# A vision-transformer block: the position table is added by VectorE, the second part is embedded group by group, and four weight tiles get their low halves from accumulating DMAs

### What does this kernel compute?

```python
patches = _patchify(x, PATCH)
proj = jnp.einsum('bnf,df->bnd', patches, W) + b
cls = jnp.broadcast_to(cls_token, (B, 1, cls_token.shape[-1]))
h = jnp.concatenate([cls, proj], axis=1) + pos_enc
h = h + attn(_layernorm(h), wq, wk, wv, wo)      # rotary q and k, softmax
h = h + moe(_layernorm(h), gate_w, w_gate, w_up, w_down, A1, B1, A3, B3, A2, B2)
```

### What was edited?

VectorE adds the table to a group in PSUM and writes the residual to SBUF (`add_places`); statistics and norm read that copy; ScalarE's copies to the residual (`keep_resid`) and the table matmuls of TensorE are gone. The constants with the table are part of `front`, and are loaded behind the six embedding pieces instead of after the second. Part 1 is embedded with all pieces of one group after another where the load allows it. The low halves of weight tiles 3, 4, 5 and 6 lose VectorE's subtractions (their `tile_lo` calls go, which the diff below leaves out) and are made by ScalarE, which writes the negated high half (the raw tile scaled by -1 and rounded), and by a DMA that GpSimd issues, which reads the raw tile from HBM again and adds it. TensorE begins with 5 filler matmuls on zeros instead of 9.

```diff
-WARM_UP = 9
+WARM_UP = 5
+DMA_LOW = (3, 4, 5, 6)
...
@@ SyncE
                 sp.dma_start(front_sb[:, at], front[:, at]).then_inc(ld_front[k], 16)
-                if k == 1:
-                    sp.dma_start(cst1[:], const1).then_inc(ld_const1, 16)
+            sp.dma_start(cst1[:], front[:, KX * FRONT:]).then_inc(ld_const1, 16)
@@ GpSimd
+            def tile_low(t):
+                pool.wait_ge(t_neg[t], 1)
+                nc.gpsimd.dma_start(ffn_lo[t][:], ffn_w[:, t, :], accum_op=ALU.add).then_inc(t_lo[t], 16)
...
             inv_std("b0", 0, GROUPS[0])
+            tile_low(3)
+            tile_low(4)
             inv_std("a1", 0, GROUPS[1])
             for n in range(NS - 1):
                 if n == 2:
+                    tile_low(5)
                     rotated_queries(1)
+                elif n == 3:
+                    tile_low(6)
@@ ScalarE
+            def tile_negated(t):
+                act.wait_ge(t_hi[t], 1)
+                nc.scalar.activation(ffn_lo[t][:], ffn_raw[t][:], ACT.Copy, scale=-1.0).then_inc(t_neg[t], 1)
...
-            for t in range(2, 7):
-                tile_hi(t)
+            tile_hi(2)
+            tile_hi(3)
+            tile_negated(3)
+            tile_hi(4)
+            tile_hi(5)
             xT_hi_part("b0")
...
             act_hi_part(0)
-            tile_hi(7)
+            tile_negated(4)
             silu(1, 0)
...
             silu(2, 0)
-            keep_resid(1, 2)
-            keep_resid(1, 3)
             xT_hi_part("a1")
             mix_hi_part(0)
             silu(2, 1)
             act_hi_part(1)
-            keep_resid(1, 0)
-            keep_resid(1, 1)
             scale_resid(0)
             act_hi_part(2)
             mix_hi_part(1)
+            tile_negated(5)
+            tile_hi(6)
             for n in range(3, NS):
                 silu(n, 0)
+                if n == 3:
+                    tile_negated(6)
                 mix_hi_part(n - 1)
@@ VectorE
+            def add_places(h, g):
+                r = group_rows(h, g)
+                dve.wait_ge(s_table, 1)
+                dve.wait_ge(tok_mm[h], g + 1 if h == 0 else (g // 2 + 1) * 2)
+                nc.vector.tensor_tensor(resid[h][0:r, g, :], tok_psum(h, g), table[0:r, :], ALU.add).then_inc(resid_ready[h], 1)
...
             for g in range(GROUPS[0]):
+                add_places(0, g)
+                if g:
+                    shift_of(0, g - 1, g)
                 embedded_stats(0, g)
...
-            tile_lo(2, (2,))
+            add_places(1, 0)
+            embedded_stats(1, 0)
             xT_lo_part("b0")
-            tile_lo(3, (0,))
+            add_places(1, 1)
+            embedded_stats(1, 1)
...
             gated(0, 1)
+            act_lo_part(0)
+            add_places(1, 2)
             embedded_stats(1, 2)
+            add_places(1, 3)
             embedded_stats(1, 3)
             for g in range(GROUPS[1]):
                 aggregate("a1", g)
             spread_of("a1", 0, GROUPS[1])
-            act_lo_part(0)
             gated(1, 0)
+            tile_lo(2, (2,))
...
@@ TensorE
-                    for part in table_r:
-                        nc.tensor.matmul(tok_psum(h, g), ident_r[0:r, 0:r], part[0:r, :], start=False, stop=False,
-                                         skip_group_check=h == 1)
...
             value_out()
+            embedding(0, (0,))
+            embedding(1, (0,))
             transpose_rows("a0", (0,))
-            embedding(1, 0, (2,))
+            embedding(0, (1,))
             transpose_rows("a0", (1,))
-            embedding(1, 0, (3,))
-            embedding(1, 0, (0, 1))
+            embedding(1, (1,))
+            embedding(0, (2,))
+            embedding(1, (2,))
             queries_keys(0, 0)
...
             common(0, 1)
-            embedding_end(1, (KX - 1,), (0, 1))
+            embedding(3, (4,))
             slot_part(0, 0, 0)
             slot_part(0, 0, 1)
-            embedding_end(1, (KX - 1,), (2,))
+            embedding(3, (5,))
             slot_part(0, 1, 0)
-            embedding_end(1, (KX - 1,), (3,))
             slot_part(0, 1, 1)
```

More of the change, by code:

```diff
@@ L75, with vit_block @@
 LO_CHUNKS = 3
+DMA_LOW = (3, 4, 5, 6)
 def group_rows(h, g):
     return min(GR, TOK[h] - g * GR)
-def vit_block(nc, front, x1, qk_w, value_w, rest_w, ffn_w, const1, const2, out):
+def vit_block(nc, front, x1, qk_w, value_w, rest_w, ffn_w, const2, out):
     ctx = ExitStack()
@@ L100, in vit_block @@
         cst2 = sb("cst2", [P, C_ALL])
-        table_r = pair("table_r", D)
+        table = sb("table", [GR, D])
         ident_r = sb("ident_r", [P, P], F32R)
@@ L156, in vit_block @@
             cst1 = sb("cst1", [P, C_FIRST], F32, early)
-            table_sum = sb("table_sum", [GR, D], F32, early)
             valout = sb("valout", [P, 2 * KD * D], F32, early)
@@ L179, in vit_block @@
         s_zeros, s_warm = sem("zeros_ready"), sem("act_table_warm")
-        s_ident, s_apart, s_rows = sem("identity_copies_ready"), sem("apart_ready"), sem("table_summed")
-        table_hi, table_lo = sem("table_hi_ready"), sem("table_lo_ready")
+        s_ident, s_apart, s_table = sem("identity_copies_ready"), sem("apart_ready"), sem("table_summed")
         qkw_hi = [sem("q_w_hi_ready"), sem("k_w_hi_ready")]
@@ L186, in vit_block @@
         t_hi = [sem(f"ffn{t}_hi_ready") for t in range(FT)]
+        t_neg = {t: sem(f"ffn{t}_negated") for t in DMA_LOW}
         t_lo = [sem(f"ffn{t}_lo_ready") for t in range(FT)]
@@ L419, in normalise @@
                 s, r = f"a{h}", group_rows(h, g)
-                nc.scalar.activation(xnorm[s][0:r, g, :], tok_psum(h, g), ACT.Identity, bias=shift[h][0:r, g:g + 1],
+                nc.scalar.activation(xnorm[s][0:r, g, :], resid[h][0:r, g, :], ACT.Identity, bias=shift[h][0:r, g:g + 1],
                                      scale=rstd[s][0:r, g:g + 1]).then_inc(xnorm_ready[s], 1)
[L423 to L427, removed]
             def xT_hi_part(s):
@@ L514, in _ @@
             nc.scalar.activation(warm[:], zeros[:, 0:1], ACT.Exp).then_inc(s_warm, 1)
[L515 to L518, removed]
             for g in range(GROUPS[0]):
@@ L573, in _ @@
                 act_hi_part(n)
-                if n == 4:
+                if n == 3:
+                    tile_hi(7)
+                elif n == 4:
                     v_copy(1)
@@ L606, in qk_w_lo @@
                                         ALU.subtract).then_inc(qkw_lo[s], 1)
+            def add_places(h, g):
[3 more added lines that the diff above has]
+                nc.vector.tensor_tensor(resid[h][0:r, g, :], tok_psum(h, g), table[0:r, :], ALU.add).then_inc(resid_ready[h], 1)
             def embedded_stats(h, g):
                 s, r = f"a{h}", group_rows(h, g)
-                dve.wait_ge(tok_mm[h], g + 1 if h == 0 else (g // 2 + 1) * 2)
-                nc.vector.bn_stats(stats[s][0:r, g, :], tok_psum(h, g)).then_inc(stats_ready[s], 1)
+                dve.wait_ge(resid_ready[h], g + 1)
+                nc.vector.bn_stats(stats[s][0:r, g, :], resid[h][0:r, g, :]).then_inc(stats_ready[s], 1)
             def aggregate(s, g):
@@ L632, in normalise_embedded @@
                 dve.wait_ge(rstd_ready["a1"], GROUPS[1])
-                nc.vector.tensor_scalar(xnorm["a1"][0:r, g, :], tok_psum(1, g), moments["a1"][0:r, g, 0:1],
+                nc.vector.tensor_scalar(xnorm["a1"][0:r, g, :], resid[1][0:r, g, :], moments["a1"][0:r, g, 0:1],
                                         rstd["a1"][0:r, g:g + 1], ALU.subtract, ALU.mult).then_inc(xnorm_late, 1)
@@ L696, in add_attention @@
                 dve.wait_ge(inv_ready, h + 1)
-                dve.wait_ge(resid_ready[h], GROUPS[h])
+                dve.wait_ge(xnorm_ready[f"a{h}"], 2)
                 for g in steps:
@@ L854, in _ @@
             dve.wait_ge(ld_const1, 16)
-            nc.vector.tensor_tensor(table_sum[:], cst1[0:GR, C_PLACE:C_IMAGE], cst1[0:GR, C_IMAGE:C_FIRST],
-                                    ALU.add).then_inc(s_rows, 1)
+            nc.vector.tensor_tensor(table[:], cst1[0:GR, C_PLACE:C_IMAGE], cst1[0:GR, C_IMAGE:C_FIRST],
+                                    ALU.add).then_inc(s_table, 1)
             nc.vector.tensor_copy(ident_r[:], cst1[:, C_ID:C_PLACE]).then_inc(s_ident, 1)
             nc.vector.tensor_copy(ident_bf[:], cst1[:, C_ID:C_PLACE]).then_inc(s_ident, 1)
-            dve.wait_ge(table_hi, 1)
-            nc.vector.tensor_tensor(table_r[1][0:GR, :], table_sum[:], as_f32(table_r[0][0:GR, :]),
-                                    ALU.subtract).then_inc(table_lo, 1)
             for g in range(GROUPS[0]):
+                add_places(0, g)
+                if g:
+                    shift_of(0, g - 1, g)
                 embedded_stats(0, g)
@@ L865, in _ @@
                 spread_of("a0", g, g + 1)
-            for g in range(GROUPS[0]):
-                shift_of(0, g, g + 1)
+            shift_of(0, GROUPS[0] - 1, GROUPS[0])
             qk_w_lo(0)
@@ L887, in _ @@
             normalise(0)
```

(94 more changed lines are left out.)

### Where does the old version spend its time?

The page is one execution under the profiler, slowest core; times in us unless marked ns, Lnnn a source line. Parts: engine busy times, 40 slices in busy tenths (PEclk is TensorE's granted clock), DMA queues, the critical chain, the costliest instruction groups (busy, mean ns, idle before and its releaser), DMA issues. The chain is left out here.

```text
span 145.8 us, 2549 instructions
## 1 busy us (share of the span) xinstructions
PE 141.1 (97%) x929; PEld 126.4 (87%) x929; DVE 92.3 (63%) x244; ACT 60.9 (42%) x141; POOL 36.7 (25%) x53
## 2 busy tenths in 40 slices
PE   6999999999999999999999999999999999999992
PEld 2687896598799899997999999889899999999981
DVE  0204998879888899839996999626143432224662
ACT  4106948862558422674125333257222315143300
POOL 1003340200067451212063021075050513405000
PEclk9999999999999999999999999999999999999999
DMA  5999999100000000000000000000010000000002
GB/s 145 331 375 416 421 410 410 58 0 0 4 0 2 0 4 0 0 0 4 0 2 0 0 4 0 0 2 4 0 49 13 0 0 4 0 0 0 2 0 104
DMA packets 3884, 10.09 MB, mean 69 GB/s; under 512 B 416, under 2 KB 1952, under 8 KB 3872
## 3 DMA queue, kind: packets, MB, share of 16 engines
q1 hardware_dynamic: 3872, 9.93, 18.0%
HBM read 9.32 MB, written 0.61 MB: 68 GB/s over the span
## 5 line engine op out<-in xcount | busy, mean ns | idle before, releaser
L796 DVE TENSOR_TENSOR act_ring<-bank,act_ring 128x222 f32<-128x222 f32 (+1 forms) x32 | 14.8, 462 | 30.8 <-PE bank L996 28.3
L496 ACT ACTIVATE act_ring<-bank 128x222 f32<-128x222 f32 (+1 forms) x32 | 13.3, 416 | 39.4 <-PE bank L996 37.2
L363 POOL TENSOR_TENSOR act_ring<-act_ring,weight 128x222 f32<-128x222 f32 (+1 forms) x15 | 14.9, 996 | 50.4 <-DVE act_ring L796 43.1
L994 PE MATMUL bank<-xT_hi,ffn_hi 128*128 128x222 f32 (+1 forms) x64 | 20.4, 319 | 0.2 <-ACT act_ring L496 0.2
L994 PE MATMUL bank<-slot_r_hi,ffn_hi 128*128 128x222 f32 (+1 forms) x64 | 20.1, 314 | 0.1
L995 PE MATMUL bank<-slot_r_lo,ffn_hi 128*128 128x222 f32 (+1 forms) x64 | 19.4, 303 | 0.0
L995 PE MATMUL bank<-xT_lo,ffn_hi 128*128 128x222 f32 (+1 forms) x64 | 19.4, 303 | 0.0
L996 PE MATMUL bank<-xT_hi,ffn_lo 128*128 128x222 f32 (+1 forms) x64 | 19.4, 303 | 0.0
L996 PE MATMUL bank<-slot_r_hi,ffn_lo 128*128 128x222 f32 (+1 forms) x64 | 19.3, 302 | 0.0
L994 PE MATMUL bank<-mixr_hi,ffn_hi 128*128 128x222 f32 (+1 forms) x48 | 14.8, 309 | 0.0
L995 PE MATMUL bank<-mixr_lo,ffn_hi 128*128 128x222 f32 (+1 forms) x48 | 14.6, 304 | 0.0
(11 more groups left out here) (163 smaller groups left out, 302.2 us busy)
## 6 DMA issues: line engine op xcount, KB each, us to landing
ffn_raw<-ffn_w SPq DMA_DIRECT2D x8, 576.0 KB, 12.2
front_sb<-front SPq DMA_DIRECT2D x6, 239.0 KB, 4.6
x_sb<-x SPq DMA_DIRECT2D x1, 555.0 KB, 7.6
valout<-value_w SPq DMA_DIRECT2D x1, 512.0 KB, 5.8
qkw_raw<-qk_w SPq DMA_DIRECT2D x2, 256.0 KB, 6.0
rest<-rest_w SPq DMA_DIRECT2D x1, 392.0 KB, 8.1
x_sb<-x SPq DMA_DIRECT2D x1, 370.0 KB, 6.8
out<-yT SPq DMA_DIRECT2D x2, 185.0 KB, 1.9
```

What stands on the lines that cost most here:

```text
L363: nc.gpsimd.tensor_tensor(at, at, weight[h][:, 1, :], ALU.mult).then_inc(act2w, 1)
L496: nc.scalar.activation(act_ring[:, n % 2, slot, 0:TOK[n // FT]], up_bank(n, 0), ACT.Silu).then_inc((silu1, silu2)[slot], 1)
L796: nc.vector.tensor_tensor(at, up_bank(n, 1), at, ALU.mult).then_inc((act1, act2)[slot], 1)
L994: nc.tensor.matmul(dst, w[0], x[0], start=start, stop=False, skip_group_check=open_bank)
```

### How fast was the old version?

| what | value |
|---|---|
| median of 3 runs (lowest to highest) | 146.64 us (146.46 to 147.02) |
| the profiled execution: its own time, its span | 147.58 us, 145.8 us |
| TensorE busy | 141.1 us, 97% of the span |
| VectorE, ScalarE, GpSimd busy | 92.3, 60.9, 36.7 us |
| DMA engines busy | over 90% of the time from 3.6 to 25.5 us, next to nothing after |
| granted TensorE clock | full throughout |
| first piece of part 1's patches (185 KB) | issued at 5.58 us, landed 6.4 us later |
| ScalarE rounding one weight tile | 1.16 us |
| VectorE `bn_stats` of one embedded group | 0.43 us at the first |

### What happened to the run time?

The edit cost 0.84% of the run time.

The changed kernel takes 148.20 us (median of 4 runs, 147.90 to 148.35) against 146.83 us: the ratio is 1.0084, 95% interval 1.0058 to 1.0110. It is slower by 0.8%, and the forecast was 144.1 us.

A forecast was written before the change was run, and what follows sets the result against it. The prediction took TensorE to bound the kernel from the first filler to the end. Its sum was 146.6 - 1.25 (front) - 1.4 (part 1's table) = 144.0 us; it predicted 144.1 us, range 142.8 to 146.0.

The forecast's parts named there:

- the forecast gain of 2.65 us: Whole kernel: 1.25 us from the start of TensorE's stream plus 1.4 us from part 1's four table pairs.
- That TensorE bounds the kernel: From first filler to end: TensorE busy 97%, so what leaves its stream counts if other engines still feed it.
- The front: Start to first query matmul: fewer fillers, no table pairs; query near 15.5 us, two more part 1 matmuls done; 1.25 us gained.
- the four fillers less: TensorE's start: five fillers end near 3.3 us, about when the first piece lands; nine ran until 5.00 us.
- Part 1's table: Four table pairs between 34.8 and 38.2 us leave TensorE: 1.25 us, with one fewer type change 1.4 us.
- a change of type: Part 1's table pairs: one fewer change from float32 to fp32r matmuls saves nearly 0.2 us.
- gains six adds, which makes room only; it was not waited for: VectorE loses twelve subtractions of 0.6 us and gains six adds; this only makes room, no gain counted.
- The other side: ScalarE's negated tiles and GpSimd's four issues each delay TensorE 1.2 us or more, or late DMA: near 149 us; slower: 0.11.

The follow-up runs named there:

- an execution that took 146.90 us with the TensorE program of before: Profiled execution of the kernel before with only tiles 3 to 6's low halves moved and GpSimd's tile 5 issue behind part 1's rotated queries and third tile's mixing; median 146.75 us.

### Why was the prediction wrong?

**The main cause, outright.** The kernel went from 146.8 to 148.2 us because the work taken off TensorE was put on other engines just ahead of steps that TensorE needs next. Two places carry the loss. VectorE's adds of the table for part 1's last two groups stand in the chain to that part's norm: with these two adds moved behind the norm the kernel took 147.47 us. And GpSimd issued tile 5's accumulating DMA ahead of part 1's rotated queries: with that issue moved behind them as well it took 146.71 us, the time of the kernel before. Both are from runs that differ from the changed kernel in these places alone (and leave the table out of the norm of the two groups). So the two places explain the 1.4 us of loss. They don't explain where the forecast gain of 2.65 us went, since with both undone nothing of it appeared; that is the next three points.

**That TensorE bounds the kernel, so that less on its stream is less time: this is the step that failed.** The forecast read it from 97% busy and one recorded wait of 0.2 us behind the start. It holds for the kernel before at its own pace. But the margins of the other engines were smaller than the gain. In an execution that took 146.90 us with the TensorE program of before (the comparison below, too), VectorE's first slot input was ready 0.48 us before its product (35.08 and 35.56 us), and the rotated keys 0.65 us before the scores (56.37 and 57.02). Once TensorE was ahead it met part 0's second norm, the slot inputs, part 1's norm and the rotated keys, and a wait or gap stood in place of the gain. TensorE's busy time did fall by 1.7 us (141.1 to 139.4).

**The front, put at 1.25 us: near in size, but not by the fillers, and worth nothing at the end.** TensorE began the first query matmul 0.24 us sooner with two embedding matmuls (0.86 us) more behind it, 1.1 us in all; the 0.24 us are within the scatter of single executions. The forecast gave the four fillers less a part in it. With nine fillers in place of five the first query started no later (14.93 against 15.27 us) and the kernel took 148.19 against 148.20 us. With five the embedding took 0.25 us per record and then waited 0.6 us for the value weights; with nine it ran at 0.22 and waited for nothing. So what the early start gained was lost before the value products, and the size came out near by luck. (In the execution with nine the loads landed some 0.4 us quicker, so that the two are even rather than nine better.) Of the lead of 1.1 us, 0.4 were left at part 0's router: 0.2 us went in a gap among the query products (16.56 to 17.01 where 16.80 to 17.04 stood), 0.2 around the transposes of part 0's second norm (0.63 against 0.45 us, with a recorded wait for VectorE ahead of them), and 0.3 in the two embedding matmuls behind them, which are now those of the group with 37 rows (0.98 us where two of 111 rows took 0.70).

**Part 1's table, put at 1.4 us: the term was mis-sized, and most of what was real of it became gaps.** A pair costs 0.24 us by its starts (34.40 to 34.64 in the execution of 146.90 us). The forecast took 0.42 us for the one that follows an embedding matmul, and 0.2 us more for a change of type. But an embedding matmul costs 0.43 us wherever it stands (two in a row 0.86); a lone one shows 0.25 us to the next start, and its other 0.18 us behind that start. They were counted for the pair, though they stay when the pair goes. Four pairs are 1.0 us. From the last matmul ahead of them to the slot weights' transposes TensorE needs 4.66 us now (34.65 to 39.31) and needed 5.55 (34.29 to 39.84), 0.89 us less. Three embedding matmuls of 111 rows (0.43 us each) left this stretch and one of 37 rows (0.65) came in, which makes 0.64 of it. So some 0.25 us of the pairs' 1.0 show, and the other 0.7 are gaps ahead of the products. The first two of these are VectorE's: the products begin at 35.49 and 36.09 us, and their slot inputs were made at 35.44 and 36.04, while the table matmuls had filled that time before. The two gaps behind them (at 37.69 and 38.21) have no recorded releaser. A 37-row matmul is followed by its product 0.65 us after its start (36.62; the product's second matmul at 37.38 less the usual 0.11), a 111-row one 0.42 us after (37.01 to 37.54 less 0.11, before). This division is an estimate from the rows; no run took the table or the narrow group back by itself.

**VectorE "gains six adds, which makes room only; it was not waited for".** By sums it was right: its busy time fell from 92.3 to 88.8 us. By place it was wrong, and this was the first half of the loss. With the subtractions put back on VectorE the changed kernel took 148.23 us, so that they were fillers; the adds are links of a chain. Part 1's spread came at 41.09 us with the adds and at 40.21 without, and the kernel took 0.73 us less without.

**The other side, named as a path to 149 us.** The rival said that ScalarE's negated tiles and GpSimd's issues, standing ahead of the mixing, could delay TensorE. It was right in place and given too little weight: with only the low halves moved, the kernel before took 148.15 us, 1.2 us more. Its form was off. One of the four issues did the damage, not all four, and neither ScalarE's passes nor the DMAs' landing mattered, since with the one issue moved the same four DMAs cost nothing (146.75 us). The keys' rotation came 1.0 us later for it (54.38 against 53.35 us, with and without, both with the adds moved), about the 0.90 us by which GpSimd's rotation of the queries came later. A VectorE subtraction beside GpSimd's operations grew to 2.9 us in the same place; it lies on a second chain that ends at the same time, and no run parts the two.

**Why the parts do not add up.** The low halves alone cost 1.2 us, and in the changed kernel they could be taken out without any gain (148.23 us). The kernel that reaches 44 us late waits less for the keys at 58. Each loss hides a part of the other, and a single undone part would have acquitted the low halves.

### What carries over to other kernels?

A busiest engine at 97% with hardly a wait says what bounds the kernel now, not how much can be taken from it. Before counting a relief in full, list for each later wait of that engine when its releaser finishes, and how much earlier the engine may come before it stands there. Work that is moved to an idle engine costs by its place in that engine's order: the two adds and the DMA issue took 0.8 and 0.9 us and cost 0.7 and 0.8 us, and the same issue placed a few operations later cost nothing. An earlier start is worth something only as far as the data are there: ask what the loads allow, too. Where several parts of a change are each suspected, undo them together as well as singly.

### What did the runs show of the hardware?

GpSimd and VectorE hold each other up. A VectorE subtraction with two SBUF inputs and an SBUF output (128x222) took 0.38 us undisturbed. In four executions it began within 0.2 us of the start of a row of three GpSimd operations, and took 2.90 to 3.16 us: it ended 0.3 us after the third. In the four others (0.44 to 1.15 us) it began later in such a row and ended 0.25 us after the operation that was under way, though the next one followed directly. So a row without a gap doesn't always shut VectorE out; what decides was not found. The Trainium skill, "SBUF — State Buffer", section "SBUF: two separate sides", says that the two engines share a port pair under an exclusive lock for a whole instruction, with the loser blocked, and that a VectorE operation with two SBUF inputs takes part in this against a GpSimd one that reads SBUF. The trace agrees, and shows that the wait can span several instructions of the other engine.

An accumulating DMA of 576 KB took GpSimd 0.87 to 1.06 us to issue and landed 6.0 us after (median of four), with no cost to the time once tile 5's issue was moved (146.75 against 146.93 us).

A float32 matmul of the 37-row group alone among 128-wide products cost about 0.2 us more than one of 111 rows (0.65 against 0.42), and the gap ahead of it was 0.20 us in place of 0.11. The Trainium skill, "TensorEngine Tiling (Array Packing)", section "Key Properties", has TensorE drained when the tiling mode changes. The trace would fit that, if a 37-row group counts as another mode; the page doesn't say so, and no run here varied the group's width by itself.
